# A gated recurrence on one core: elementwise work on pairs of chunks instead of single chunks

### Which function is being tuned?

```python
def reference(x, cond_1024, W, b, alpha):        # x: 8 x 1024 x 512, fp32
    Wh, Wz = W[:, :512], W[:, 512:]
    leak = 1.0 - alpha
    def step(h, z_t):                            # h: 8 x 512
        gate = sigmoid(h @ Wh.T + z_t @ Wz.T + b)
        h_new = tanh(h * leak + gate * z_t)
        return h_new, h_new
    _, hs = scan(step, cond_1024, swapaxes(x, 0, 1))   # 1024 steps, one after the other
    return x + swapaxes(hs, 0, 1)
```

### Which lines change?

Sum, sigmoid, scan, tanh and both splittings work on two neighbouring chunks at once (16 columns), twice a step instead of four times. The two chunks of a pair share a PSUM bank for their partial sums, and another for the sums, gates and arguments; the one set of these that lay in SBUF is gone. The order of the recurrent passes, of ScalarE's and of VectorE's instructions is written for two groups. The semaphores count pairs, and GpSimd's splitting of the first h and the matmuls that open a step go by pairs too.

```diff
-    LEFT = [(2, 1, 2)]
-    PASSES = ([p for p in parts_of((0, 0), (1, 0), (2, 0), (3, 0), (0, 1), (1, 1), (2, 1)) if p not in LEFT]
-              + parts_of((0, 2), (0, 3), (1, 2), (1, 3)) + LEFT
-              + parts_of((2, 2), (2, 3), (3, 1), (3, 2), (3, 3)))
+    PASSES = parts_of((0, 0), (1, 0), (0, 1), (1, 1), (2, 0), (2, 1), (0, 2), (1, 2), (0, 3), (1, 3),
+                      (3, 0), (3, 1), (2, 2), (3, 2), (2, 3), (3, 3))
     assert sorted(PASSES) == [(j, k, w) for j in chunks for k in chunks for w in range(PARTS)]
-    FINAL = {j: max(i for i, p in enumerate(PASSES) if p[0] == j) for j in chunks}
-    SUM_AT, GATE_AT, ARG_AT, AUX_COLS = 0, B, 3 * B, 5 * B
+    FINAL = {p: max(i for i, q in enumerate(PASSES) if q[0] // 2 == p) for p in pairs}
...
-                        if k == arrived:
+                        if k // 2 == arrived:
+                            pe.wait_ge(h_split[arrived], now + 1)
                             arrived += 1
-                            pe.wait_ge(h_split[k], now + 1)
-                        mm = pe.matmul(part_sets(j), w_block("h", w, j, k), upper(hist[:, before, :, cols(k)]),
-                                       start=False, stop=(i == FINAL[j]), skip_group_check=True)
-                        if i == FINAL[j]:
-                            mm.then_inc(gate_mm[j], 1)
+                        p = j // 2
+                        mm = pe.matmul(part_sets(p)[:, :, cols(j % 2)], w_block("h", w, j, k),
+                                       upper(hist[:, before, :, cols(k)]),
+                                       start=False, stop=(i == FINAL[p]), skip_group_check=True)
+                        if i == FINAL[p]:
+                            mm.then_inc(gate_mm[p], 1)
...
                     sigmoid(0, now)
                     sigmoid(1, now)
-                    sigmoid(2, now)
                     tanh(0, s_body, now)
-                    sigmoid(3, now)
                     tanh(1, s_body, now)
-                    tanh(2, s_body, now)
-                    tanh(3, s_body, now)
...
-            def sum_sets(j, now):
-                dve.wait_ge(gate_mm[j], now + 1)
-                dve.tensor_reduce(aux[j][:, SUM_AT:SUM_AT + B], part_sets(j).rearrange("p a c -> p c a"),
-                                  AX.X, ALU.add).then_inc(pre_sum[j], 1)
-            def mix(j, slot, now):
-                dve.wait_ge(gated[j], now + 1)
-                if j == 0:
+            def sum_sets(p, now):
+                dve.wait_ge(gate_mm[p], now + 1)
+                dve.tensor_reduce(aux[p][:, SUM_AT:SUM_AT + PB], part_sets(p).rearrange("p a c -> p c a"),
+                                  AX.X, ALU.add).then_inc(pre_sum[p], 1)
+            def mix(p, slot, now):
+                dve.wait_ge(gated[p], now + 1)
+                if p == 0:
                     dve.wait_ge(leaked, now + 1)
-                dve.tensor_tensor_scan(arg_pairs(j), gate_pairs(j),
-                                       zu[:, slot, cols(j), :].rearrange("p c two -> p (c two)"),
-                                       0.0, ALU.mult, ALU.add).then_inc(mixed[j], 1)
+                dve.tensor_tensor_scan(arg_pairs(p), gate_pairs(p),
+                                       zu[:, slot, pair_cols(p), :].rearrange("p c two -> p (c two)"),
+                                       0.0, ALU.mult, ALU.add).then_inc(mixed[p], 1)
...
                     sum_sets(0, now)
+                    mix(0, slot, now)
                     sum_sets(1, now)
-                    sum_sets(2, now)
-                    mix(0, slot, now)
-                    sum_sets(3, now)
+                    rest(0)
+                    third(0)
                     mix(1, slot, now)
-                    mix(2, slot, now)
-                    rest(0)
-                    mix(3, slot, now)
-                    third(0)
                     rest(1)
-                    rest(2)
                     third(1)
-                    rest(3)
-                    third(2)
-                    third(3)
```

More of the change, by code:

```diff
@@ L46, in cond_resid_kernel, with pair_cols @@
     chunks = range(CH)
+    PAIRS = CH // 2
+    PB = 2 * B
+    pairs = range(PAIRS)
     def parts_of(*blocks):
         return [(j, k, w) for j, k in blocks for w in range(PARTS)]
-    LEFT = [(2, 1, 2)]
-    PASSES = ([p for p in parts_of((0, 0), (1, 0), (2, 0), (3, 0), (0, 1), (1, 1), (2, 1)) if p not in LEFT]
-              + parts_of((0, 2), (0, 3), (1, 2), (1, 3)) + LEFT
-              + parts_of((2, 2), (2, 3), (3, 1), (3, 2), (3, 3)))
+    PASSES = parts_of((0, 0), (1, 0), (0, 1), (1, 1), (2, 0), (2, 1), (0, 2), (1, 2), (0, 3), (1, 3),
+                      (3, 0), (3, 1), (2, 2), (3, 2), (2, 3), (3, 3))
     assert sorted(PASSES) == [(j, k, w) for j in chunks for k in chunks for w in range(PARTS)]
-    FINAL = {j: max(i for i, p in enumerate(PASSES) if p[0] == j) for j in chunks}
-    SUM_AT, GATE_AT, ARG_AT, AUX_COLS = 0, B, 3 * B, 5 * B
+    FINAL = {p: max(i for i, q in enumerate(PASSES) if q[0] // 2 == p) for p in pairs}
+    SUM_AT, GATE_AT, ARG_AT, AUX_COLS = 0, PB, 3 * PB, 5 * PB
     def cols(j):
         return slice(j * B, (j + 1) * B)
+    def pair_cols(p):
+        return slice(p * PB, (p + 1) * PB)
     ctx = ExitStack()
@@ L92, in cond_resid_kernel @@
         ybuf = sb("ybuf", [P, 2, BLK, COLS], fp32)
-        aux_s = sb("aux_s", [P, AUX_COLS], fp32)
         set_bank = [pb(f"set_bank{j}") for j in chunks]
-        aux = [aux_s if j == 1 else pb(f"aux_bank{j}") for j in chunks]
+        aux = [pb(f"aux_bank{p}") for p in pairs]
         in_bank = pb("in_bank")
@@ L121, in cond_resid_kernel @@
         summed_y = sem("summed_y")
[L122 to L126, removed]
+        gate_mm = [sem(f"gate_mm{p}") for p in pairs]
+        pre_sum = [sem(f"pre_sum{p}") for p in pairs]
+        gated = [sem(f"gated{p}") for p in pairs]
+        mixed = [sem(f"mixed{p}") for p in pairs]
+        h_full = [sem(f"h_full{p}") for p in pairs]
         h0_rest = sem("h0_rest")
-        h_rest = [sem(f"h_rest{j}") for j in chunks]
-        h_split = [sem(f"h_split{j}") for j in chunks]
+        h_rest = [sem(f"h_rest{p}") for p in pairs]
+        h_split = [sem(f"h_split{p}") for p in pairs]
         block = ctx.enter_context(nc.Block())
@@ L135, in upper, with part_sets, gate_pairs, arg_pairs @@
             return ap.bitcast(bf16)[..., 1::2]
[L137 to L145, removed]
+        def part_sets(p):
+            return set_bank[p][:, 0:PARTS * PB].rearrange("p (a c) -> p a c", a=PARTS)
+        def gate_pairs(p):
+            return aux[p][:, GATE_AT:GATE_AT + 2 * PB]
+        def arg_pairs(p):
+            return aux[p][:, ARG_AT:ARG_AT + 2 * PB]
         def w_block(m, w, j, k):
@@ L231, in _ @@
             pool.wait_ge(h0_rest, 1)
[L232 to L235, removed]
+            for p in pairs:
+                rest = hist[:, BODY - 1, 1, pair_cols(p)]
+                pool.tensor_tensor(hist[:, BODY - 1, 2, pair_cols(p)], rest, upper(rest), ALU.subtract)\
+                    .then_inc(h_split[p], 1)
             pool.wait_ge(leak_link, 2 + CH)
@@ L263, in emit @@
                     if last and s_body == BODY - 1:
-                        for j in chunks:
-                            pool.wait_ge(h_full[j], now + 1)
+                        for p in pairs:
+                            pool.wait_ge(h_full[p], now + 1)
                     elif r != 2:
@@ L300, in open_step @@
                 parity, s = divmod(slot, BLK)
-                for j in chunks:
-                    pe.matmul(part_sets(j), ident[:], upper(zpart[:, parity, s, :, cols(j)]),
+                for p in pairs:
+                    pe.matmul(part_sets(p), ident[:], upper(zpart[:, parity, s, :, pair_cols(p)]),
                               start=True, stop=False, skip_group_check=True)
@@ L355, in emit @@
                             pe.wait_ge(in_split, now + 1 + BLK)
-                        for j in chunks:
-                            pe.wait_ge(pre_sum[j], now + 1)
+                        for p in pairs:
+                            pe.wait_ge(pre_sum[p], now + 1)
                         open_step((s_body + 1) % BODY)
@@ L404, in _, with sigmoid, tanh @@
                     copy_z(0, n)
[L406 to L416, removed]
+            def sigmoid(p, now):
+                act.wait_ge(pre_sum[p], now + 1)
+                nc.scalar.activation(gate_pairs(p)[:, 1::2], aux[p][:, SUM_AT:SUM_AT + PB], ACT.Sigmoid)\
+                    .then_inc(gated[p], 1)
+            def tanh(p, slot, now):
+                act.wait_ge(mixed[p], now + 1)
+                nc.scalar.activation(hist[:, slot, 0, pair_cols(p)], arg_pairs(p)[:, 1::2], ACT.Tanh)\
+                    .then_inc(h_full[p], 1)
             def emit(t, dmas, last):
@@ L467, in split_x, with second_part, third_part @@
                     .then_inc(x_rest if a == 1 else x_split, 4 * len(pieces))
[L469 to L477, removed]
```

(54 more changed lines are left out.)

### Where does the old version spend its time?

How to read it: one execution, slowest core, us unless ns; L and a number is a source line. 1 busy time by engine, 2 the same in 40 slices (tenths; PEclk the granted TensorE clock), 3 DMA queues, 4 the chain that set the end, 5 groups by cost and what they waited for, 6 DMA issues and landing times.

```text
span 2258.0 us, 162741 instructions
## 1 busy us (share of the span) xinstructions
PE 2064.0 (91%) x62504; PEld 1955.2 (87%) x62504; DVE 2058.4 (91%) x17923; ACT 1298.7 (58%) x8721; POOL 333.7 (15%) x785
## 2 busy tenths in 40 slices
PE   8999999999999999999999999999999999999987
PEld 8888888888888888888888888888888888888886
DVE  8999899999999999999999999999999999999988
ACT  5555555555555555555555555555555555555554
POOL 3111111111111111111111111111111111111110
PEclk9999999999999999999999999999999999999995
DMA  1000000000000000000000000000000000000000
GB/s 55 23 23 14 23 17 20 23 14 23 23 14 23 14 23 23 13 23 23 14 23 14 23 23 14 23 21 16 23 14 23 23 14 23 18 18 23 14 18 13
DMA packets 20724, 45.68 MB, mean 20 GB/s; under 512 B 2608, under 2 KB 2608, under 8 KB 20016
## 3 DMA queue, kind: packets, MB, share of 16 engines
q1 hardware_dynamic: 19584, 35.66, 4.7%
q10 hardware_dynamic: 432, 0.02, 0.0%
HBM read 18.89 MB, written 16.78 MB: 16 GB/s over the span
## 4 chain that ended last, share of the span: by engine, by line
DVE 46%; PE 39%; ACT 8%; issue 7%; DMA 0%; POOLq 0%; DVEq 0%
PE set_bank L339 38%; DVE aux_bank L534 20%; DVE aux_bank L524 15%; ACT aux_bank L409 8%; DVE aux_s L534 4%; DVE hist L471 4%; DVE hist L477 4%; PE in_bank L293 1%; PE set_bank L302 0%; DMA wz_whole<-wz_dram 0%; DVE wz_rest L454 0%; DVE wh_rest L454 0%; DVE zpart L500 0%; DVE wz_part L459 0%; DVE xpart L466 0%
## 5 line engine op out<-in xcount | busy, mean ns | idle before, releaser
L339 PE MATMUL set_bank<-hist,wh_part 128*128 128x24 bf16 x49152 | 1405.4, 173 | 173.4 <-DVE hist L477 163.7
L339 PEld LDWEIGHTS set_bank<-hist,wh_part 128*128 128x128 bf16 x49152 | 1306.6, 96 | 270.2 <-DVE hist L477 262.4
L409 ACT ACTIVATE aux_bank<-aux_bank 128x8 f32<-128x8 f32 x3072 | 497.8, 162 | 894.4 <-DVE aux_bank L524 894.3
L524 DVE TENSOR_REDUCE aux_bank<-set_bank 128x8 f32<-128x24 f32 x3072 | 588.7, 192 | 180.6 <-PE set_bank L339 147.9
L293 PE MATMUL in_bank<-xpart,wz_part 128*128 128x128 bf16 x9072 | 677.0, 218 | 0.0
L477 DVE TENSOR_TENSOR hist<-hist 128x8 f32<-128x8 f32 x4092 | 616.0, 162 | 0.0
L534 DVE TENSOR_TENSOR_SCAN aux_bank<-aux_bank,zu 128x16 f32<-128x16 f32 x3072 | 594.8, 194 | 1.7
L471 DVE TENSOR_TENSOR hist<-hist 128x8 f32<-128x8 f32 x4092 | 575.6, 161 | 0.0
L415 ACT ACTIVATE hist<-aux_bank 128x8 f32<-128x8 f32 x3072 | 539.3, 176 | 51.8
L293 PEld LDWEIGHTS in_bank<-xpart,wz_part 128*128 128x128 bf16 x9072 | 522.6, 96 | 0.0
L248 POOL TENSOR_TENSOR zpart<-zpart 128x128 f32<-128x128 f32 x504 | 201.8, 400 | 883.7 <-DVE zu L481 878.7
(11 more groups left out here) (31 smaller groups left out, 67.1 us busy)
## 6 DMA issues: line engine op xcount, KB each, us to landing
xpart<-x_dram SPq DMA_DIRECT2D x64, 256.0 KB, 2.7
y_dram<-ybuf SPq DMA_DIRECT2D x64, 256.0 KB, 2.2
wz_whole<-wz_dram SPq DMA_DIRECT2D x4, 256.0 KB, 4.7
wh_whole<-wh_dram SPq DMA_DIRECT2D x4, 256.0 KB, 5.9
alpha_s<-alpha_dram ACTq DMA_DIRECT2D x1, 2.0 KB, 4.0
hist<-h_dram ACTq DMA_DIRECT2D x1, 16.0 KB, 4.4
bias_s<-bias_dram ACTq DMA_DIRECT2D x1, 2.0 KB, 4.7
```

Source lines behind the costliest of these rows:

```text
L339: mm = pe.matmul(part_sets(j), w_block("h", w, j, k), upper(hist[:, before, :, cols(k)]), start=False, stop=(i == FINAL[j]), skip_group_ch ...
L409: nc.scalar.activation(gate_pairs(j)[:, 1::2], aux[j][:, SUM_AT:SUM_AT + B], ACT.Sigmoid)\
L524: dve.tensor_reduce(aux[j][:, SUM_AT:SUM_AT + B], part_sets(j).rearrange("p a c -> p c a"), AX.X, ALU.add).then_inc(pre_sum[j], 1)
```

### How long did it take before?

| | before |
|---|---|
| time, median of 3 | 2257.53 us (2256.87 to 2259.84) |
| span of the profiled execution | 2258.0 us |
| TensorE matmul busy | 2064.0 us, 91% |
| VectorE busy | 2058.4 us, 91%, 17923 instructions |
| ScalarE busy | 1298.7 us, 58%, 8721 instructions |
| chain that ended last | DVE 46%, PE 39%, ACT 8%, issue 7% |
| granted TensorE clock | 9 tenths or more in all slices but the last |

### What was expected?

The prediction took each step to be bound by the dependence cycle back to the first recurrent matmul, with both pairs chained by instruction order. Its hops summed to 2.87 us; 1024 x 2.87 + 60 is 2999 us, taken as 2970 (2860 to 3080).

### What happened to the run time?

New time over old: 1.3323, so slower.

The paired kernel takes 3009.91 us, the median of 4 runs (3008.66 to 3014.17), against 2258.69 us for the kernel before in the same runs. The ratio is 1.3323 with a 95% interval of 1.3298 to 1.3348: a third slower.

What follows compares the result with a forecast made beforehand.

Steps and rivals of the forecast that it cites:

- The sum of the cycle: Dependent hops of one step through both pairs, from first sum to first sum: 2.87 us, 0.72 more than before.
- 12 passes, and on to the sum: TensorE's passes after pair 1 arrives: about 27 ns each, 0.46 us, plus 0.02 to pair 0's sum.
- the 60 us outside the steps: Prologue and tail of the kernel: about 60 us left beside 1024 steps, added unchanged to the new steps.
- the discount: Whole kernel: some gaps may overlap better than summed, so 2970 us was taken instead of 2999.
- The other side: VectorE's throughput, not latency, sets the step: halving small instructions saves about 0.1 us a step, about 2150 us; faster 0.02.

### Why was the prediction right in direction and size, and where it missed?

The prediction was 2970 us (2860 to 3080), with a chance of 0.97 for slower. The kernel takes 3009.91 us, against 2258.69 before.

**The main cause.** The order of the instructions chains the two pairs into one cycle. ScalarE has the second sigmoid ahead of the first tanh, and VectorE has the second scan behind the first pair's third part. With only these two places exchanged, the paired kernel takes 2627.5 us instead of 3009.9: 382 of the 751 us come back. ScalarE's exchange alone gives 166 us, VectorE's alone 185 us. TensorE's clock rose with each of them, but it isn't what gives the time, as the median step at either level shows (in us, of the steps through which one level held, without the loop's last 32 steps; for the paired kernel at 2.4 GHz the 39 steps whose passes had run before the clock fell back):

| kernel | at 1.2 GHz | at 2.4 GHz |
|---|---|---|
| before | none | 2.15 |
| paired | 2.86 | 2.83 |
| ScalarE's exchange | 2.69 | 2.65 |
| VectorE's exchange | 2.65 | 2.62 |
| both exchanges | 2.48 | 2.44 |

The step grew by 0.71 us, from 2.15 at the higher level to 2.86 at the lower. Of these 0.39 are the order, 0.03 the clock, and 0.29 are left with both exchanges. The last part is the grouping itself with this order of passes: pair 0's sum waits for 30 passes where chunk 0's sum waited for 26 (0.10 us), TensorE still waits for pair 1 between its eighteenth and nineteenth pass (0.10 us), and the hops from the end of these passes back to the first take 1.40 us instead of 1.32. No other order of the passes was run.

**The sum of the cycle held.** The step was forecast as a sum of hops round a cycle through both pairs. Predicted terms beside those read from the timeline after, in us:

| term | predicted | measured |
|---|---|---|
| first sum to sigmoid | 0.24 | 0.25 |
| sigmoid to scan | 0.20 | 0.20 |
| scan to second sum | 0.15 | 0.14 |
| second sum to sigmoid | 0.24 | 0.22 |
| second sigmoid to first tanh | 0.11 | 0.08 |
| tanh to first splitting | 0.22 | 0.21 |
| first splitting to third part | 0.20 | 0.21 |
| third part to second scan | 0.12 | 0.10 |
| second scan to tanh | 0.25 | 0.25 |
| tanh to splitting | 0.22 | 0.22 |
| two splittings to the matmul | 0.44 | 0.44 |
| 12 passes, and on to the sum | 0.48 | 0.54 |
| step | 2.87 | 2.86 |

The method was to write down the order of each engine's queue, follow what is ready when, and price each hop from one step of the trace before. It works here because every hop stays what it was when only its width grows. A wider scan takes 227 ns instead of 194, a wider part sum 203 instead of 192, a first splitting 176 instead of 161.

**Missed: the clock.** The prediction said nothing of it. TensorE's granted clock is 0.526 over the run instead of 0.980. It fell within 5 us of the first step; from there on TensorE waited in each step for the third part of either pair. With 7 idle matmuls a step (of the identity, into a bank that nobody reads) put in front of these two waits the clock is 0.987, the median step 2.83 us and the kernel 2928.6 us. So the clock is a side effect: at most 81 of 751 us go with it, and 31 us by the step. It costs so little because the passes are small. The last 12 of them take 0.51 us at the lower level and 0.48 at the higher (a step with ScalarE's exchange alone), while 9 matmuls of 128 columns take 1.12 and 0.66 us, which the gap holds. The starts of two passes lie 27 ns apart at the lower level and 25 at the higher (medians of the paired kernel). The Trainium skill says in "TensorE: Matmul & The Clock Gate", section "Wait — 56ns, not 53.3ns?", that the distance between two matmuls doesn't drop below about 25 ns however few columns they have. An estimate from this figure of the Trainium skill: a pass of 24 columns is 20 ns of work at 1.2 GHz, under the floor at either level, so the clock should change nothing in the distance of passes. The traces agree at the higher level (25 ns); at the lower the passes lie 2 ns above that floor.

**Missed: the 60 us outside the steps.** They were called prologue and tail and taken as fixed. Only about 20 us are. The other 39 us were long steps, 28 us of it at the boundaries of the loop of 32 steps (2.9 to 3.4 us where the median step is 2.15), and after the change they are 58 us, all of it there. With that the sum comes to 1024 x 2.86 + 20 + 58 = 3007 us. Why a crossing costs more now is open.

**Missed: the discount.** The terms added to 2999 us, and 2970 was taken because gaps might overlap better. They did so by 0.09 us in all (mostly second sum, second sigmoid and third part), and the slower passes with two hops took 0.08 back. The sum itself was nearer, but that it meets the step to 0.01 us is in part luck: a clock that nobody had forecast made up for hops that were taken too long.

**The other side.** The way to a faster kernel was that VectorE's throughput set the step. VectorE's busy time fell from 91% of the span to 55% while the time rose by a third. And the hops of the kernel before, with VectorE 91% busy, were as short as those behind idle time now (sigmoid to scan 0.20 us in both, tanh to first splitting 0.21 in both). So its throughput had not been the limit: its small instructions overlap on their engine, and their busy shares add up to more than they cost.

### What carries over to other kernels?

In a recurrence, count the hops of the dependence cycle and not the instructions: halving the instructions of engines that run late only because of latency frees busy time that nobody waits for. With few groups in flight the order within each engine's queue decides. An instruction put ahead of one whose input comes earlier adds the other group's whole latency to the cycle, and two exchanged lines were worth 382 us here. Walk through each queue and ask at every place whether a later instruction could already run. Then look inside the pieces that a chain of waits shows as one: with both places exchanged the wait for pair 1 in the middle of 30 passes stood in none of them, and only the starts of the single passes gave it away.

### What was not expected of the hardware?

- The granted clock fell to the lower level with TensorE's matmuls busy for 90% of the span; before it was 0.980 at 91%. Part of that busy share is there only because each matmul takes longer at the lower level (173 ns on average before, 181 after), so it doesn't warn. The traces show the weight loads idle twice a step, 0.22 and 0.19 us, where the kernel before has one such stretch of 0.26 us.
- Seven matmuls of 128 columns a step in those gaps kept the clock at 0.987 and made the kernel 2.7% faster, though they compute nothing. Where the gaps are shorter than they are, they cost time: the step with both exchanges went from 2.44 us at full clock to 2.50.
- A crossing of the loop's back edge costs from 0.15 us (paired kernel, idle matmuls in every step) to over 3 us (both exchanges, without them). Neither the mean granted clock nor idle matmuls at the top of the body alone account for it; its cause is open.
